# Causal attention on one core: keys kept once and contracted over a head's 32 rows, first-pass causal mask moved into VectorE's maximum

### What is the reference?

```python
q = q * cos + _rotate_half(q) * sin
k = k * cos + _rotate_half(k) * sin
scores = jnp.einsum('bhqd,bhkd->bhqk', q, k) / math.sqrt(hd)      # S = 2048, hd = 8, 16 heads
causal = jnp.triu(jnp.ones((S, S), dtype=bool), k=1)
scores = jnp.where(causal[None, None], -jnp.inf, scores)
attn = jax.nn.softmax(scores, axis=-1)
attn_out = jnp.einsum('bhqk,bhkd->bhqd', attn, v)
attn_out = jnp.transpose(attn_out, (0, 2, 1, 3)).reshape(B, S, D) @ Wo + bo
x = x + attn_out
h = _layer_norm(x, ln2_g, ln2_b)
h = jax.nn.gelu(h @ W1 + b1, approximate=False) @ W2 + b2
...
# then: router, top 2 of 9 experts, silu(x Wg) * (x Wu) Wd, weighted sum
```

### What was edited?

The keys are kept once, in `kT`, copied from PSUM in one instruction where four were; `S` and `U` slice both operands to the head's 32 partitions. The mask matmul is gone: for a diagonal block VectorE adds the mask and takes the maximum in one `tensor_tensor_reduce`, which also writes the masked scores to one of two scratch tiles, and which waits for the instruction of the item before it. GpSimd prepares one float32 mask of 512 columns and no longer clears `kz`.

```diff
--- before.py
+++ after.py
@@ -247,8 +247,8 @@
         shift = sb("shift", [P, T])
         mhalf = sb("mhalf", [P, T])
         ident = sb("ident", [P, P])
-        identb = sb("identb", [P, P], BF16)
-        maskb = sb("maskb", [P, P], BF16)
+        cmask = sb("cmask", [P, W])
+        masked_scores = [sb(f"masked_scores{n}", [P, W]) for n in range(2)]
         wqkv_sb = sb("wqkv_sb", [P, 3 * D])
         wo_sb = sb("wo_sb", [P, D])
         w1_sb = sb("w1_sb", [P, FF])
@@ -273,7 +273,7 @@
         qg = sba("qg", [P, T, G, R])
         kg = sba("kg", [P, T, G, R])
         vg = sba("vg", [P, T, G, R])
-        kz = sba("kz", [P, G, S], F32R)
+        kT = sba("kT", [P, S], F32R)
         qT = [sba(f"qT{n}", [P, W], F32R) for n in range(2)]
         qmT = [sba(f"qmT{n}", [P, W], F32R) for n in range(3)]
         probs = [sba(f"probs{n}", [P, G, W]) for n in range(NPS)]
@@ -409,14 +409,12 @@
                 pool.sem_inc(c, 1)
             pool.memset(mhalf[:], -0.5).then_inc(consts, 1)
             pool.memset(ident[:], 0.0).then_inc(consts, 1)
-            pool.memset(identb[:], 0.0).then_inc(consts, 1)
-            pool.memset(maskb[:], 0.0).then_inc(consts, 1)
-            pool.wait_ge(consts, 4)
-            for m in (ident, identb):
-                pool.affine_select(out=m[:], in_=m[:], compare_op=ALU.not_equal, fill=1.0, base=0,
-                                   pattern=[[-1, P]], channel_multiplier=1).then_inc(consts, 1)
-
-            pool.affine_select(out=maskb[:], in_=maskb[:], compare_op=ALU.is_ge, fill=NEG, base=0,
+            pool.memset(cmask[:], 0.0).then_inc(consts, 1)
+            pool.wait_ge(consts, 3)
+            pool.affine_select(out=ident[:], in_=ident[:], compare_op=ALU.not_equal, fill=1.0, base=0,
+                               pattern=[[-1, P]], channel_multiplier=1).then_inc(consts, 1)
+
+            pool.affine_select(out=cmask[:, W - P:W], in_=cmask[:, W - P:W], compare_op=ALU.is_ge, fill=NEG, base=0,
                                pattern=[[-1, P]], channel_multiplier=1).then_inc(consts, 1)
             pool.iota(iota[:], [[1, E]], base=0, channel_multiplier=0,
                       allow_small_or_imprecise_dtypes=True).then_inc(consts, 1)
@@ -429,7 +427,6 @@
             pool.wait_ge(var_ready, 1)
             pool.tensor_tensor(rstd1[:], var1[:], mhalf[:], ALU.pow).then_inc(pow_done, 1)
             pool.tensor_tensor(rstd[:], var[:], mhalf[:], ALU.pow).then_inc(pow_done, 1)
-            pool.memset(kz[:].bitcast(F32), 0.0).then_inc(consts, 1)
 
             def power(s, first):
 
@@ -471,7 +468,7 @@
                         pool.affine_select(out=edge, in_=edge, compare_op=ALU.is_ge, fill=0.0, base=0,
                                            pattern=[[0, G], [1, P]], channel_multiplier=-1).then_inc(masked, 1)
 
-            pool.wait_ge(consts, 14)
+            pool.wait_ge(consts, 11)
             pool.wait_ge(ld_c, 16 * 4)
             pre = [x for x in tally(PRE) if x[0][0] in "kqv"]
             for c in range(NS):
@@ -594,9 +591,7 @@
                         act.wait_ge(at_full, count(n, "turn"))
                         if kind == "K":
                             c = args[0]
-                            for h in range(G):
-                                rows = slice(h * R, (h + 1) * R)
-                                last = act.activation(kz[rows, h, c * W:(c + 1) * W], tp[rows, :], ACT.Copy)
+                            last = act.activation(kT[:, c * W:(c + 1) * W], tp, ACT.Copy)
                         else:
                             last = act.activation(queries(kind, args[0])[:], tp, ACT.Copy)
                         last.then_inc(at_free, 1)
@@ -759,15 +754,22 @@
                             v.wait_ge(max_ready, count(n, "M", -1))
                             v.sem_inc(passed, 1)
                         v.wait_ge(mx_full, count(n, "U"))
-                        v.tensor_reduce(out=mpart[s % 2][:, i, h, c:c + 1], in_=smax[BANK[MAXIMA.index(args)]][:, 0:width],
-                                        axis=AX, op=ALU.max).then_inc(mx_free, 1)
+                        bank = smax[BANK[MAXIMA.index(args)]]
+                        if c < s:
+                            v.tensor_reduce(out=mpart[s % 2][:, i, h, c:c + 1], in_=bank,
+                                            axis=AX, op=ALU.max).then_inc(mx_free, 1)
+                        else:
+                            v.sem_inc(passed, 1)
+                            if MAXIMA.index(args) > 1 or nxt:
+                                v.wait_ge(mx_free, count(n, "U", -1))
+                                v.sem_inc(passed, 1)
+                            v.tensor_tensor_reduce(out=masked_scores[MAXIMA.index(args) % 2][:, 0:width], in0=bank[:, 0:width], in1=cmask[:, W - width:W],
+                                                   scale=1.0, scalar=NEG, op0=ALU.add, op1=ALU.max,
+                                                   accum_out=mpart[s % 2][:, i, h, c:c + 1]).then_inc(mx_free, 1)
                     if on_vector(kind, args):
                         c = args[0]
                         v.wait_ge(at_full, count(n, "turn"))
-                        for h in range(G):
-                            rows = slice(h * R, (h + 1) * R)
-                            last = v.tensor_copy(kz[rows, h, c * W:(c + 1) * W], tp[rows, :])
-                        last.then_inc(at_free, 1)
+                        v.tensor_copy(kT[:, c * W:(c + 1) * W], tp).then_inc(at_free, 1)
                     if kind == "M":
                         s = args[0]
                         v.wait_ge(mx_free, count(n, "U", 1))
@@ -933,7 +935,7 @@
         def _(pe):
             for c in credits["pe"]:
                 pe.sem_inc(c, 1)
-            pe.wait_ge(consts, 8)
+            pe.wait_ge(consts, 6)
             pe.wait_ge(ld_w, 16 * 10)
 
             def turn(src):
@@ -1003,14 +1005,14 @@
                         earlier = 0 if items is pre else PRE_N["U"]
                         if n["U"] + earlier > BEFORE[m]:
                             pe.wait_ge(mx_free, (g * NE) * G + (earlier + n["U"] + 1 - BEFORE[m]))
-                        q = qT[s % 2][:, i * P:(i + 1) * P]
+                        rows = slice(h * R, (h + 1) * R)
+                        q = qT[s % 2][rows, i * P:(i + 1) * P]
                         bank = smax[BANK[m]]
                         if c < s:
-                            pe.matmul(bank, q, kz[:, h, c * W:(c + 1) * W], start=True, stop=True).then_inc(mx_full, 1)
+                            pe.matmul(bank, q, kT[rows, c * W:(c + 1) * W], start=True, stop=True).then_inc(mx_full, 1)
                         else:
                             wide = (i + 1) * P
-                            pe.matmul(bank[:, 0:wide], q, kz[:, h, c * W:c * W + wide], start=True, stop=False)
-                            pe.matmul(bank[:, wide - P:wide], identb[:], maskb[:], start=False, stop=True).then_inc(mx_full, 1)
+                            pe.matmul(bank[:, 0:wide], q, kT[rows, c * W:c * W + wide], start=True, stop=True).then_inc(mx_full, 1)
                     if kind == "S":
                         s, b, h = args
                         k = STEPS.index((s, b)) * G + h
@@ -1019,7 +1021,8 @@
                             pe.wait_ge(at_free, count(n, "turn", 1))
                         if n["S"] > BEFORE[k] or items is not pre:
                             pe.wait_ge(exp_done, count(n, "S", -BEFORE[k]))
-                        pe.matmul(sT[BANK[k]][:, 0:W - off], kz[:, h, b * P:(b + 1) * P], qmT[QM[s]][:, off:W],
+                        rows = slice(h * R, (h + 1) * R)
+                        pe.matmul(sT[BANK[k]][:, 0:W - off], kT[rows, b * P:(b + 1) * P], qmT[QM[s]][rows, off:W],
                                   start=True, stop=True).then_inc(st_full, 1)
                     if kind == "X":
                         values(args[0], grp)

```

### What did one profiled run look like?

One profiled execution on the slowest core, in us unless ns is written; L12 is line 12 of the kernel. 1 busy time (PEld: TensorE's weight loads), 2 busy tenths in 40 slices (PEclk: granted clock), 3 DMA queues, 4 the chain that ended last, 5 costly groups with the idle time before them and its releaser, 6 DMA issues.

```text
span 931.5 us, 15983 instructions
## 1 busy us (share of the span) xinstructions
PE 853.5 (92%) x4432; PEld 514.4 (55%) x4432; DVE 655.7 (70%) x1268; ACT 544.5 (58%) x1071; POOL 206.7 (22%) x291
## 2 busy tenths in 40 slices
PE   2658999999999999999999999888699999999997
PEld 1335555455555455454555554356577677676675
DVE  2999887387785577683778872146877777777776
ACT  2302766766576767576667668633355555655653
POOL 7362020102111001201010101176702212112112
PEclk9769999999999999999999999979599999999999
DMA  4000000000000000000000000032000000000001
GB/s 98 1 0 1 1 1 2 1 1 2 3 2 1 1 1 1 4 1 1 2 1 1 1 1 1 1 117 70 23 1 1 0 0 0 0 0 0 0 0 45
DMA packets 15048, 9.06 MB, mean 10 GB/s; under 512 B 4128, under 2 KB 14848, under 8 KB 14976
## 3 DMA queue, kind: packets, MB, share of 16 engines
q1 hardware_dynamic: 12768, 7.39, 2.9%
q10 hardware_dynamic: 2208, 0.80, 0.4%
HBM read 7.14 MB, written 1.05 MB: 9 GB/s over the span
## 4 chain that ended last, share of the span: by engine, by line
PE 77%; DVE 10%; issue 6%; ACT 4%; POOL 1%; DMA 1%; DVEq 1%; SPq 0%; ACTq 0%; POOLq 0%
PE ps L1022 15%; PE ps L970 14%; PE ps L1009 9%; PE ps L1135 8%; PE ps L1012 6%; PE ps L1104 5%; PE ps L1106 5%; PE ps L1105 5%; DVE mpart L762 3%; PE ps L996 3%; PE ps L1013 2%; PE ps L1062 2%; ACT probs L610 2%; PE ps L1125 2%; ACT kz L599 1%
## 5 line engine op out<-in xcount | busy, mean ns | idle before, releaser
L762 DVE TENSOR_REDUCE mpart<-ps 128x1 f32<-128x512 f32 (+3 forms) x640 | 355.1, 605 | 84.5 <-PE ps L1009 43.1
L610 ACT ACTIVATE probs<-ps 128x512 f32<-128x512 f32 (+3 forms) x640 | 302.3, 542 | 146.0 <-PE ps L1022 144.4
L1022 PE MATMUL ps<-qmT,kz 128*128 128x512 f32 (+3 forms) x640 | 245.2, 408 | 15.0 <-ACT probs L610 7.8
L1022 PEld LDWEIGHTS ps<-qmT,kz 128*128 128x128 f32 x640 | 118.3, 191 | 86.0 <-ACT probs L610 69.4
L1009 PE MATMUL ps<-kz,qT 128*128 128x512 f32 x384 | 161.8, 426 | 2.2 <-DVE mpart L762 0.7
L970 PE MATMUL ps<-probs,vg 128*32 128x512 f32 (+3 forms) x1280 | 149.9, 541 | 1.3 <-ACT probs L610 1.1
L471 POOL TENSOR_SCALAR_AFFINE_SELECT probs<-probs 128x512 f32<-128x512 f32 x64 | 40.6, 635 | 351.0 <-ACT probs L610 351.0
L1009 PEld LDWEIGHTS ps<-kz,qT 128*128 128x128 f32 x384 | 72.1, 188 | 70.1 <-DVE mpart L762 60.2
L900 DVE TENSOR_TENSOR h_lo<-hexp,h_hi 128x512 fp32r<-128x512 f32 (+1 forms) x108 | 89.1, 828 | 26.5 <-ACT h_hi L639 26.5
L651 ACT ACTIVATE gate<-ps 128x512 f32<-128x512 f32 (+1 forms) x108 | 63.8, 594 | 61.1 <-PE ps L1106 61.1
L917 DVE TENSOR_TENSOR hexp<-gate,ps 128x512 f32<-128x512 f32 (+1 forms) x108 | 74.2, 687 | 34.9 <-PE ps L1106 20.2
(11 more groups left out here) (141 smaller groups left out, 885.3 us busy)
## 6 DMA issues: line engine op xcount, KB each, us to landing
wgu<-in_L_ffn_Wg SPq DMA_DIRECT2D x9, 176.0 KB, 2.3
wgu<-in_L_ffn_Wu SPq DMA_DIRECT2D x9, 176.0 KB, 2.5
wdn<-in_L_ffn_Wd SPq DMA_DIRECT2D x9, 128.0 KB, 2.5
x_in<-in_L_attn_x SPq DMA_DIRECT2D x4, 256.0 KB, 4.4
out<-attn SPq DMA_DIRECT2D x4, 256.0 KB, 2.5
w_sb<-in_L_attn_W ACTq DMA_DIRECT2D x2, 256.0 KB, 4.9
wdn<-in_L_ffn_Wd SPq DMA_DIRECT2D x9, 48.0 KB, 2.6
wqkv_sb<-in_L_attn_Wqkv ACTq DMA_DIRECT2D x1, 192.0 KB, 3.4
```

Source lines behind the costliest of these rows:

```text
L610: act.activation(probs[k % NPS][:, h, off:W], sT[BANK[k * G + h]][:, 0:W - off], ACT.Exp, scale=SCALE).then_inc(exp_done, 1)
L762: v.tensor_reduce(out=mpart[s % 2][:, i, h, c:c + 1], in_=smax[BANK[MAXIMA.index(args)]][:, 0:width], axis=AX, op=ALU.max).then_inc(mx_fre ...
L1022: pe.matmul(sT[BANK[k]][:, 0:W - off], kz[:, h, b * P:(b + 1) * P], qmT[QM[s]][:, off:W], start=True, stop=True).then_inc(st_full, 1)
```

### How long did it take before?

| | us |
|---|---|
| time before, median of 3 (lowest to highest) | 932.66 (930.5 to 934.59) |
| span of the profiled execution | 931.5 |
| busy in it: PE / DVE / ACT / POOL | 853.5 / 655.7 / 544.5 / 206.7 |
| `S` matmuls (L1022), busy | 245.2, x640 |
| `U` matmuls (L1009, L1012), busy | 161.8, x384 and 88.9, x256 |
| mask matmuls (L1013), busy | 60.7, x256 |
| maxima on DVE (L762), busy | 355.1, x640 |
| exponentials on ACT (L610), busy | 302.3, x640 |

### Did it help?

Change in run time: +15.4%.

The kernel after takes 1086.26 us (median of 4, 1071.18 to 1098.55) against 933.62 us before: ratio 1.1543, 95% interval 1.1463 to 1.1622. It is 153 us slower. Ratios and intervals here go by the faster executions of a kernel alone (two of these four, 1071.18 and 1083.5 us), the times are medians over all, and the profiled execution of the kernel after is the longest of the four.

What follows compares the result with a forecast made beforehand. The prediction took TensorE to bound the attention, with VectorE right behind: -16 (mask matmuls) - 15 (key copies) - 35 (overlap) + 26 (masked maxima) = -40 us, so 893 us, 8 in 10 between 860 and 932.

Steps and rivals of the forecast that it cites:

- TensorE sets the pace at full clock, 97% busy: Attention, about 540 us: TensorE 97% busy at full clock, VectorE and ScalarE near 70%; score matmuls hold 55% of the waits.
- The lower clock: Attention: TensorE, less densely used, falls from full clock for part of it, giving about 970 us; slower given 0.13 in all.
- Neighbouring score matmuls of different heads run side by side: Attention: neighbouring S and U on different TensorE rows overlap, by itself removing up to half of the 55% of waits.
- VectorE is right behind, so the overlap brings 35 us: Attention: VectorE limits what overlap can collect; 35 us booked, mostly in steps with few maxima.
- The 7% allowed for: Attention steps with five maxima: VectorE holds 3.08 of 3.32 us, so they can shrink by 7% at most.
- The mask matmuls give back 16 us, the masked maxima cost 26: Attention: dropping mask matmuls saves about 3% of 540 us, 16 us; 256 two-input maxima cost 0.1 us more each, 26 us.
- the fear of a far dearer maximum: VectorE in the attention: each masked maximum costs 0.4 us more than a plain one, giving about 970 us; slower given 0.13 in all.
- One key copy for four gives back 15 us: Key copies in the attention: one instruction for four saves three quarters of their 3.8% of the waits, 15 us.

### Why was the prediction wrong?

**The main cause.** The score matmuls on 32 rows leave TensorE at 1.2 GHz through most of the attention (mean granted clock 0.50 to 0.61 in stretches of 100 us from 100 to 700 us of the span; before, 0.98 to 1.00 between 100 and 600). With that part of the change alone, mask matmul and four key copies kept, the kernel took 1187.4 us against 933.5, clock 0.50 between 400 and 500 us of the span; with the other part alone (128-row matmuls, mask in VectorE's instruction) it took 941.1 us at a clock of 1.00. With the whole change it took 1086.3 us. Everything that TensorE does in the attention pays: the value matmuls, which the change leaves alone, went from 149.9 us busy to 251.1, 101 us more, where the attention as a whole grew by 162.

It is the rows and not what comes with them. With all heads on the same 32 rows, so that nothing overlapped and 512-column matmuls followed each other every 0.43 us, the clock was 0.50 and the time 1372.6 us. With 64 rows, and the mask in VectorE's instruction, the clock was 0.83 to 0.93 by stretch and the time 969.9, against 1.00 and 941.1 with 128. With 32 rows in the first pass only, it was up to 1.00 around the steps that have no first-pass matmul and 0.50 between. The 32-row matmuls do not pin the clock: it also rose, to 0.90 for 10 us, in the kernel with all heads on one strip, where the second pass alone ran on 32 rows beside value matmuls and transposes. How the chip counts this was not measured. Nor is it the busy share (92.1% at a clock of 0.98 in one stretch with 128 rows, 100% at 0.50 with one strip), nor the data: before the change 96 of the 128 rows met zeros, and the clock was 1.00.

**Step by step.**

- *TensorE sets the pace at full clock, 97% busy.* True of the kernel before, and carried over without asking what would become of the clock: this is the step that failed. The forecast of 893 us, 40 less than before, took every TensorE term at 2.4 GHz. The lower clock stood in the prediction as the way to the other side, "for part of the attention" and about 970 us; it held for most of it, and the time was 1086.
- *Neighbouring score matmuls of different heads run side by side.* They do: three of 512 columns in 0.80 us at half clock, where one after the other they start 0.43 us apart. The Trainium skill's "TensorE: Matmul & The Clock Gate", Part 3, says so of matmuls in distinct row groups, and the trace agrees. Giving each head its own rows instead of one strip for all was worth up to 185 us, mostly at the low clock.
- *VectorE is right behind, so the overlap brings 35 us.* VectorE is right behind, more closely than booked. At full clock on 64 rows, where pairs overlap, a step with five maxima took 3.30 us, against 3.32 before; VectorE's five maxima held 3.08 of it in both. The 7% allowed for in such steps was not there. How much there would be on 32 rows at full clock, in the steps with few maxima (six of a group's 40 have none and six have two), was not measured over a whole kernel.
- *The mask matmuls give back 16 us, the masked maxima cost 26.* Together +10 us; done alone, at full clock, this part cost 7.5 us (941.1 against 933.5; ratio 1.0076, 1.0048 to 1.0103). The new instruction is as long as the old one (425 against 419 ns for 256 columns) and is followed by an 83 ns read of the accumulator. So the fear of a far dearer maximum was unfounded, and the net was near the forecast; what each of its two terms was worth was not measured. On 32-row score matmuls the same part is worth far more: the mask matmul takes all 128 rows, started 0.72 us behind the 32-row ones before it, and kept the next pair of heads from running beside them. Taking it out saved 98 us there (1187.4 to 1089.7), with a somewhat higher clock beside it (0.53 to 0.64 by stretch against 0.50 to 0.59).
- *One key copy for four gives back 15 us.* At the low clock it gave 3 us by the medians and about 11 by the faster executions, within the 27 us spread of the kernel's executions. At full clock it can't be had without the 32 rows, and was not measured.

### What carries over to other kernels?

Before cutting the rows of a matmul in a kernel that TensorE bounds, ask what the clock will do: columns and the busy share hardly change, yet with 32 rows the clock was at half for most of the time, with 64 it wavered, and all other TensorE work in the stretch slowed with it. Zero padding to 128 rows, which looks wasteful, kept 2.4 GHz and was the faster kernel. Read PEclk beside the busy share, and ask what engine is next before booking an overlap: here VectorE held 3.08 of 3.32 us of the step already.

### What did the runs show of the hardware?

- The granted clock followed the rows of the score matmuls at over 90% busy time: 0.97 to 1.00 with 128, 0.83 to 0.93 with 64, 0.50 to 0.64 with 32 (means over stretches of 100 us through the attention, from 100 us on). It was no fixed ceiling: from 420 us on the kernel after had short passages at 1.00, around diagonal blocks (422 to 426 us) and where the first pass had run out (740 to 750 us), with its score matmuls on 32 rows.
- Changing between 32 and 128 rows costs time by itself: alternating 512-column matmuls started 0.72 to 0.73 us apart at 1.2 GHz, against 0.43 among 32-row ones of one strip. With 32 rows in the first pass only, the kernel took 1465.8 us, more than with 32 rows in both passes and no overlap (1372.6).
